# Local attention of layer 1: the scores of two heads on two row groups of TensorE, queries stored once, scores and shifts by pairs

## The chip, the cores and the metric

The kernel runs on all eight cores of one Trainium2 chip. Each core has TensorE (PE in the profile, its weight loads PEld), VectorE (DVE), ScalarE (ACT), GpSimd (POOL) and the DMA queues (SP issues them). The metric is the device time of one execution in microseconds, which is that of the slowest core. All work is in float32, in which one matmul of the program shows as two records in the trace, two passes one after the other, while a transpose shows as one.

## The reference

Two blocks, each an attention and a feed-forward part, are computed for a batch of 2 sequences of 1024 tokens and 128 channels. The change is in the second part of the second block, a small transformer of depth 2 with local attention. What it computes, cut to what matters:

```python
def _layer(x, wqkv, qs, ksc, wo, lg, lb, w1, b1, w2, b2):
    h = shift_token(x)
    q, k, v = split(h @ wqkv)                  # 8 heads of 64
    q, k = l2norm(q) * qs, l2norm(k) * ksc
    q, k = rotary_xpos(q, k)
    o = local_attention(q, k, v)               # each query sees its window of 64 and the one before
    x = x + o @ wo
    ...                                        # token shift, layer norm, GELU feed-forward
for l in range(2):
    x = _layer(x, ...)
```

In `local_attention` the scores are `8 * q @ k.T`, masked to `i - 64 <= j <= i`, followed by a softmax and the product with v.

## The kernel before

The program is written engine by engine, stage after stage; a barrier ends each stage, and semaphores order the engines inside it. Each core computes a few query tiles of 128 rows of one sequence. The early stages (expert feed-forward, pruned attention of layer 0, the delta rule) take some 838 us; then two layers of the local attention follow, each a short preparation, `window_stage`, a token shift, a norm and the feed-forward part. `window_stage` is the only function that the change touches. It runs twice, with `QT = 3` tiles in each run.

A tile `t` of `window_stage` goes as follows. `m.hT` holds the tokens transposed. PE projects them to queries, keys and values (`project`, L1669). ScalarE squares queries and keys (`square`, L1768), VectorE sums the squares (`norm`, L1841) and makes the rotary products (`products`, L1846 to L1859), GpSimd takes the inverse root (L1637) and scales (L1643). PE turns queries and keys (`turn_qk`, L1677), and ScalarE copies them out of PSUM: `take_queries` (L1778) into `m.qT_t`, `take_keys` (L1783) into `m.kwin`, which holds the 64 keys before the tile and the tile's 128, for two heads in each column block: the even head in partitions 0 to 63, the odd one in 64 to 127. `m.qT_t` has a block for every head, with that head's 64 partitions filled and the other 64 zero, so that a matmul over all 128 partitions picks one head. GpSimd writes the zeros once in each run (L1646, L1648).

Then come the heads. `scores(t, h)` (L1685) is a matmul of 128 rows and 192 columns into one of two PSUM banks (`SB + h % 2`). `shift(t, h)` on VectorE (L1875) adds the mask and finds the row's extreme, `exp(t, h)` on ScalarE (L1788) makes the probabilities, PE turns them (`turn_probs`, L1704), VectorE copies the turned ones of even heads (L1888) and ScalarE those of odd heads (L1799), and `values` (L1711) multiplies with v. The score of head n stands two heads ahead of the turn of head n − 2 and three ahead of the values of head n − 3. At the end VectorE divides by the sums (L1897, L1898), PE turns the result (L1732) and projects it (`wo`, L1738), and VectorE adds it to the residual (L1908, L1911).

The work for tile t + 1 (projections, squares, norms, products, turns, copies) is written between the heads of tile t, at fixed steps of the loops over `n` in each engine's `turn`; this order is by hand and no scheduler alters it. On VectorE the products of queries stand at n = 6 and those of keys at n = 8. The first two scores of tile t + 1 stand ahead of tile t's output projection.

Of the kernel before, what the change touches and what calls it, by code (L numbers as in the profile page):

```python
# [11 lines left out]
ACT = mybir.ActivationFunctionType  # L12
# [4 lines left out]
P = 128  # L17
# [22 lines left out]
DEPTH, H2, HD2, WIN = 2, 8, 64, 64  # L40
INNER = H2 * HD2
HID = int(D * 4 * 2 / 3)
HCH = [(0, 128), (128, 128), (256, HID - 256)]
KW = WIN + P
# [3 lines left out]
OWN = NT // SHARE  # L48
# [37 lines left out]
def bcast(ap, *shape):  # L86

    return ap.to_broadcast(list(shape))
# [1519 lines left out]
def window_stage(nc, m, a, l):  # L1608

    with signals(nc, "qkv_done sq_ready ss_ready prod_ready v_ready rot_ready qk_turned qT_ready "  # L1610
                     "kT_ready scores_done shifted probs_ready p_turned evac_a evac_d values_done y_ready "
                     "o_turned oT_ready wo_done hc_ready ch rn_ready window_moved padded bounded "
# [4 lines left out]
            o_turned, oT_ready, wo_done, hc_ready, chs, rn_ready, window_moved, padded, bounded,  # L1617
            terms_ready, loaded, ctx_done, ctx_sq_ready, ctx_v_ready, ctx_ss_ready, ctx_terms, ctx_prod,
            ctx_bounded, ctx_rn, ctx_rot, ctx_turned, ctx_kT, exp_loaded):
        HD = HD2 // 2  # L1620

        QB, OB, VB, TB, SB, YB = 0, 1, 2, 3, 5, 7
        pairs = m.qT_t.rearrange("p (a b) q -> p a b q", b=2)
        with nc.Block() as block:
# [6 lines left out]
            def _(pool):  # L1631
# [28 lines left out]
                for t in range(QT - 1):  # L1660
                    rotate(t + 1)

                    pool.wait_ge(scores_done, t * H2 + H2)
                    nc.gpsimd.tensor_copy(m.kwin[:, :, 0:WIN], m.kwin[:, :, P:KW]).then_inc(window_moved, 1)

            @block.tensor
            def _(pe):
                def project(t, j):
                    nc.tensor.matmul(m.ps[:, QB + j, :], m.hT[:, (t + 1) * P:(t + 2) * P],  # L1669
                                     m.wqkv[:, j * INNER:(j + 1) * INNER], start=True,  # L1670
                                     stop=True).then_inc(qkv_done, 1)
# [10 lines left out]
                def scores(t, h):  # L1682
                    if h >= 2:
                        pe.wait_ge(shifted, t * H2 + h - 1)
                    nc.tensor.matmul(m.ps[:, SB + h % 2, 0:KW], m.qT_t[:, h, :], m.kwin[:, h // 2, :], start=True,  # L1685
                                     stop=True).then_inc(scores_done, 1)

                def first_scores(t):
                    pe.wait_ge(qT_ready, t * 2 + 2)
# [3 lines left out]
                    scores(t, 1)  # L1693

                def turn(t, more):
# [46 lines left out]
                for bank, j in ((OB, 1), (VB, 2)):  # L1742
                    nc.tensor.matmul(m.ps[:, bank, :], m.hT[:, 0:P], m.wqkv[:, j * INNER:(j + 1) * INNER], start=True,
                                     stop=True).then_inc(ctx_done, 1)
# [14 lines left out]
                pe.wait_ge(padded, 2)  # L1759
                first_scores(0)  # L1760
                for t in range(QT):
                    turn(t, t + 1 < QT)

            @block.scalar
            def _(act):
# [63 lines left out]
                act.wait_ge(padded, 2)  # L1829
# [4 lines left out]
                for t in range(QT):  # L1834
                    turn(t, t + 1 < QT)

            @block.vector
            def _(dve):
# [12 lines left out]
                def products(t, j):  # L1851
                    def table(i, a, b):
                        return bcast(m.rope[:, 2 * j + i, t + 1:t + 2, a:b], P, H2, b - a)
# [8 lines left out]
                def context():  # L1862
# [4 lines left out]
                           lambda i, a, b: bcast(m.rope[:, 2 + i, 0:1, a:b], P, H2, b - a), m.ctx_rot, m.ctx_rot2, ctx_terms)  # L1867
# [3 lines left out]
                def shift(t, h):  # L1871
                    if h >= 4:
                        dve.wait_ge(p_turned, t * H2 + h - 3)
                    dve.wait_ge(scores_done, t * H2 + h + 1)
                    nc.vector.tensor_tensor_reduce(m.pw[:, h % 4, P - WIN:2 * P], m.ps[:, SB + h % 2, 0:KW],  # L1875
                                                   m.band[:, t, :], 1.0, 3.0e38,
                                                   ALU.add, ALU.min, m.nmaxw[:, h:h + 1]).then_inc(shifted, 1)

                def turn(t, more):
                    for n in range(2, H2 + 3):  # L1880
                        if n < H2:
                            shift(t, n)
                        h = n - 2
# [21 lines left out]
                    hv = m.hc[:, t, :]  # L1905
                    if t < QT - OWN:
# [13 lines left out]
                for t in range(QT):  # L1920
                    turn(t, t + 1 < QT)
# [168 lines left out]
def share_buffers(m):  # L2090
# [49 lines left out]
    m.qT_t, m.ow, m.oT = part("yT", KE + 5 * INNER, H2, P), part("yT", KE + 2 * INNER, INNER), part("yT", KE + 3 * INNER, INNER)  # L2140
# [63 lines left out]
def batch_row(nc, m, a, out, x_in, early_in, late_in, tables_in, result_ready, x_out):  # L2204
# [28 lines left out]
    for l in range(0, DEPTH):  # L2233
# [3 lines left out]
        window_stage(nc, m, a, l)  # L2237
# [118 lines left out]
```

## Time and profile before

| what | us |
|---|---|
| three runs | 1017.39, 1019.78, 1019.87 |
| median | 1019.78 |
| span of the profiled execution, slowest core (3) | 1016.8 |
| spans of the eight cores | 1007.4 to 1016.8 |
| first layer's window stage, first to last tile, core 3: starts of the scores | 857.51, 875.87, 894.57 |
| second layer's: starts of the scores | 945.33, 964.14, 982.95 |

The device time of the profiled execution itself is not among the three runs; its span is what can be set beside them. The page's first part gives the busy time of each engine over the whole span (PE 84%), which says little about one stage: a tile is read from the timeline, where each row has the start, the length, the engine and line, the operation, and in brackets how long the engine was idle before it and what ended that. Matmuls overlap in the pipeline, so the distance from one start to the next is the time a matmul costs, not the length in its row.

### The profile page before, as it was taken

The page shows a single profiled execution, that of the slowest core. Times are in us where ns is not written, and L with a number is a line of the kernel's source. Part 1 is how long each engine was busy: PE and PEld are TensorE (multiplying, and loading weights), DVE is VectorE, ACT ScalarE, POOL GpSimd, SP SyncE. Part 2 cuts the span into 40 slices and gives each one's busy share as a digit, 9 for nine tenths or more (in the row PEclk, how much of TensorE's full clock was granted, in tenths as well). Part 3 has the DMA queues.
Part 4 walks back from the last instruction along what each step waited for, and adds up shares of the span by engine and source line. Part 5 has one row for each costly group of instructions (what it writes and reads, how often), then busy time and mean ns, then how long its engine had stood idle before and what let it go on. Part 6 is the DMA issues. An engine that isn't in the chain of part 4 may idle for free. (4 is left out here: it accounts for less than half of the span.)

```text
span 1016.8 us, 15007 instructions; the slowest of 8 cores (1007.4 to 1016.8 us)
## 1 busy us (share of the span) xinstructions
PE 854.2 (84%) x5059; PEld 582.6 (57%) x5059; DVE 639.6 (63%) x1972; ACT 472.2 (46%) x1095; POOL 140.0 (14%) x116
## 2 busy tenths in 40 slices
PE   4859787667999999999999755999999966876895
PEld 2423222244666666666666443988888953763684
DVE  4459999889555555555555177688788724645452
ACT  1069999743555565555655053122211014533452
POOL 1300000254000000000000004122233003302320
PEclk9977878678999999999999975899999956878787
DMA  5000000000000000000000001000000000002000
GB/s 118 9 22 21 22 21 11 1 8 2 8 2 8 2 8 9 2 9 1 9 1 2 0 1 67 1 1 1 2 1 1 1 0 26 1 1 92 0 1 6
DMA packets 10859, 12.70 MB, mean 12 GB/s; under 512 B 3136, under 2 KB 8128, under 8 KB 10784
## 3 DMA queue, kind: packets, MB, share of 16 engines
q1 hardware_dynamic: 10784, 11.75, 4.0%
q8 instruction: 41, 0.67, 0.3%
q14 instruction: 34, 0.28, 0.1%
HBM read 11.61 MB, written 0.13 MB: 12 GB/s over the span
## 5 line engine op out<-in xcount | busy, mean ns | idle before, releaser
L663 PE MATMUL ps<-kT,qT 128*128 128x512 f32 (+3 forms) x384 | 150.8, 506 | 10.0 <-DVE nmax L763 8.0
L763 DVE CUSTOM_DVE_ANT_0 prob<-ps,pen 128x256 f32<-128x256 f32 (+7 forms) x128 | 96.5, 757 | 79.5 <-PE ps L663 76.8
L850 ACT ACTIVATE prob<-prob,nmax 128x256 f32<-128x256 f32 (+7 forms) x128 | 98.7, 771 | 40.6 <-DVE nmax L763 38.3
L288 ACT ACTIVATE yT<-pen,cand 128x1024 bf16<-128x1024 f32 (+1 forms) x124 | 114.1, 924 | 0.6
L683 PE MATMUL ps<-ident,prob 128*128 128x128 f32 x576 | 89.6, 283 | 5.0 <-ACT pT L862 2.7
L663 PEld LDWEIGHTS ps<-kT,qT 128*128 128x128 f32 x384 | 64.8, 198 | 46.1 <-issue 31.3
L700 PEld LDWEIGHTS ps<-pT,v 128*64 128x64 f32 x1152 | 63.3, 138 | 45.0 <-issue 43.8
L683 PEld LDWEIGHTS ps<-ident,prob 128*128 128x128 f32 x576 | 66.2, 143 | 34.5 <-issue 26.9
L700 PE MATMUL ps<-pT,v 128*64 128x128 f32 x1152 | 78.4, 281 | 7.7 <-DVE pT L775 4.5
L862 ACT ACTIVATE pT<-ps 128x512 f32<-128x512 f32 (+2 forms) x96 | 52.3, 544 | 35.0 <-PE ps L683 34.1
L775 DVE COPY pT<-ps 128x128 f32<-128x128 f32 (+3 forms) x96 | 46.8, 488 | 34.0 <-PE ps L683 34.0
L314 DVE TENSOR_SCALAR_CACHE_REDUCE yT<-pen,cand 128x640 bf16<-128x640 f32 (+2 forms) x93 | 62.5, 697 | 0.4
L867 ACT ACTIVATE rsums<-ps 128x128 f32<-128x128 f32 x64 | 17.8, 278 | 76.0 <-PE ps L705 76.0
L560 PE MATMUL ps<-hid,pack 128*128 128x512 f32 x36 | 28.9, 898 | 25.8 <-DVE hid L471 25.8
L950 POOL MEMSET wk<- 128x1 f32 x1 | 0.1, 98 | 340.4 <-SPq L947 340.4
L1875 DVE CUSTOM_DVE_ANT_0 yT<-ps,band 128x192 f32<-128x192 f32 x48 | 17.1, 356 | 44.0 <-PE ps L1685 43.9
L1372 ACT ACTIVATE pT<-ps,dec 128x128 f32<-128x128 f32 x64 | 18.3, 368 | 54.0 <-PE ps L1244 54.0
L1387 ACT ACTIVATE vw<-ps 128x128 f32<-128x128 f32 x16 | 4.4, 278 | 78.4 <-PE ps L1289 78.4
L787 DVE TENSOR_TENSOR yT<-ps,rsums 128x128 f32<-128x128 f32 x64 | 18.3, 286 | 34.5 <-ACT rsums L867 34.3
L1266 PE MATMUL ps<-silu,prob 128*128 128x128 f32 x256 | 35.1, 288 | 4.8 <-DVE silu L1420 4.6
L645 PE MATMUL ps<-xnT,wst 128*128 128x512 f32 x64 | 31.9, 625 | 7.0 <-PEq L65 7.0
L1266 PEld LDWEIGHTS ps<-silu,prob 128*128 128x128 f32 x256 | 31.6, 196 | 8.5 <-DVE silu L1420 7.2
(374 smaller groups left out, 1756.4 us busy)
## 6 DMA issues: line engine op xcount, KB each, us to landing
pack<-in_packs SPq DMA_DIRECT2D x9, 256.0 KB, 2.6
wst<-in_qkv_packs SPq DMA_DIRECT2D x8, 192.0 KB, 2.3
wqkv<-in_wqkv SPq DMA_DIRECT2D x2, 768.0 KB, 5.1
srelu<-in_rope SPq DMA_DIRECT2D x2, 512.0 KB, 3.4
w<-in_w SPq DMA_DIRECT2D x2, 341.0 KB, 2.9
xp<-in_x SPq DMA_DIRECT2D x1, 512.0 KB, 4.0
wprojT<-in_wprojT SPq DMA_DIRECT2D x1, 512.0 KB, 3.8
wo<-in_wo SPq DMA_DIRECT2D x2, 256.0 KB, 6.7
```

Of the source, the lines that this page charges most:

```text
L288: nc.scalar.activation(m.junk[:, joff(t):joff(t) + P * (t + 1)], m.pen[:, t, 0:P * (t + 1)], ACT.Sign, bias=m.candf[:, i:i + 1], scale=-1. ...
L314: n = self.add(nc.vector.tensor_scalar(m.junk[:, joff(t):joff(t) + P * (t + 1)], m.pen[:, t, 0:P * (t + 1)], m.candf[:, i:i + 1], 0.0, ALU ...
L560: ins = nc.tensor.matmul(m.ps[:, 6 + half, :], m.pack[:, s, 2 * P:3 * P], m.hid[:, half, :], start=False, stop=False, skip_group_check=True)
L645: nc.tensor.matmul(m.ps[:, 2 * j + half, :], m.wst[:, j * P:(j + 1) * P], m.xnT[:, half * HALF:(half + 1) * HALF], start=True, stop=True). ...
L663: ins = nc.tensor.matmul(m.ps[:, SB[h] + a // HALF, 0:b - a], m.qT[:, h, t * P:(t + 1) * P], m.kT[:, a:b], start=True, stop=True)
L683: ins = nc.tensor.transpose(m.ps[:, GB[g % 2], (k - k0) * P:(k - k0 + 1) * P], m.prob[:, u % 4, k * P:(k + 1) * P], m.ident[:])
L700: nc.tensor.matmul(m.ps[r, bank, 0:P], m.v[:, k, r], m.pT[:, h, k, :], start=(k == 0), stop=(k == t))
L763: nc.vector.tensor_tensor_reduce(m.prob[:, u % 4, 0:w], m.psf[:, SB[h] * HALF:SB[h] * HALF + w], m.pen[:, t, 0:w], 1.0, 3.0e38, ALU.add, A ...
L775: nc.vector.tensor_copy(m.pT[:, u % 2, k0:k1, :].rearrange("p k q -> p (k q)"), m.ps[:, GB[1], 0:(k1 - k0) * P]).then_inc(evac_d, 1)
L850: nc.scalar.activation(m.prob[:, u % 4, 0:w], m.prob[:, u % 4, 0:w], ACT.Exp, bias=m.nmax[:, u % 4:u % 4 + 1], scale=-1.0, accum_out=m.esu ...
L862: nc.scalar.activation(m.pT[:, u % 2, k0:k1, :].rearrange("p k q -> p (k q)"), m.ps[:, GB[0], 0:(k1 - k0) * P], ACT.Copy).then_inc(evac_a, 1)
L1266: ins = nc.tensor.matmul(bank(k + g)[:, h, :], lhs[:, g * G + h, :], rhs[:, g * G + h, :], start=True, stop=True)
```

## The change

The queries of a pair of heads are stored once, in the layout of the keys: `m.qT_t` shrinks from 8 blocks to 4, one copy of 128 partitions replaces two of 64, and GpSimd's zeros go, with the semaphore `padded`. `scores(t, pair)` makes both heads' scores by two matmuls of 64 partitions each, on partitions 0 to 63 and 64 to 127, into the two banks; the pair signals once. A pair waits for both shifts of the pair before. VectorE's shifts come in twos, at even n. A new argument `first` is 0 in the only call. `PAIRS2` is 4.

```diff
-                def scores(t, h):
-                    if h >= 2:
-                        pe.wait_ge(shifted, t * H2 + h - 1)
-                    nc.tensor.matmul(m.ps[:, SB + h % 2, 0:KW], m.qT_t[:, h, :], m.kwin[:, h // 2, :], start=True,
-                                     stop=True).then_inc(scores_done, 1)
+                def scores(t, pair):
+
+                    if pair:
+                        pe.wait_ge(shifted, t * H2 + 2 * pair)
+                    for h in range(2):
+                        r = slice(h * HD2, (h + 1) * HD2)
+                        ins = nc.tensor.matmul(m.ps[:, SB + h, 0:KW], m.qT_t[r, pair, :], m.kwin[r, pair, :], start=True,
+                                               stop=True)
+                    ins.then_inc(scores_done, 1)
...
-                        if n < H2:
-                            scores(t, n)
+                        if n < H2 and n % 2 == 0:
+                            scores(t, n // 2)
...
-                    for j in range(2):
-                        r = slice(j * HD2, (j + 1) * HD2)
-                        nc.scalar.activation(pairs[r, :, j, :], m.ps[r, TB, :].rearrange("p (a q) -> p a q", a=4), ACT.Copy
-                                             ).then_inc(qT_ready, 1)
+                    nc.scalar.activation(m.qT_t, m.ps[:, TB, :].rearrange("p (a q) -> p a q", a=PAIRS2),
+                                         ACT.Copy).then_inc(qT_ready, 1)
...
-                    dve.wait_ge(scores_done, t * H2 + h + 1)
+                    dve.wait_ge(scores_done, t * PAIRS2 + h // 2 + 1)
...
-                        if n < H2:
+                        if n < H2 and n % 2 == 0:
                             shift(t, n)
+                            shift(t, n + 1)
...
-                nc.gpsimd.memset(pairs[HD2:P, :, 0, :], 0.0).then_inc(padded, 1)
-                pool.wait_ge(padded, 1)
-                nc.gpsimd.memset(pairs[0:HD2, :, 1, :], 0.0).then_inc(padded, 1)
-                pool.wait_ge(padded, 2)
```

PE in the first tile of a layer, from the first score to the score of head 4, before. Names are tiles: `yT` holds turned queries and probabilities, `pen` the keys, `xv` the tokens, `ps` is PSUM.

```order
L1685 MATMUL ps<-pen,yT 128x192 x3
L1704 MATMUL ps<-ident,yT 128x128 x2
L1669 MATMUL ps<-wqkv,xv 128x512
L1685 MATMUL ps<-pen,yT 128x192
L1704 MATMUL ps<-ident,yT 128x128 x2
L1669 MATMUL ps<-wqkv,xv 128x512
L1711 MATMUL ps<-yT 128x64 x2
L1685 MATMUL ps<-pen,yT 128x192
```

PE at the same place in the changed kernel, from the first pair to pair 2:

```order
L1684 MATMUL ps<-pen,yT 128x192 x4
L1703 MATMUL ps<-ident,yT 128x128 x2
L1665 MATMUL ps<-wqkv,xv 128x512
L1703 MATMUL ps<-ident,yT 128x128 x2
L1665 MATMUL ps<-wqkv,xv 128x512
L1710 MATMUL ps<-yT 128x64 x2
L1684 MATMUL ps<-pen,yT 128x192 x2
```

The score of head 3 has moved ahead of the turn of head 0, and that of head 5 stands with that of head 4.

VectorE in the first tile, from the shift of head 6 to the end of the second products, before (a shift is two rows; L1888 copies turned probabilities, L1846 to L1859 are products):

```order
L1875 ISA yT,nmaxw<-ps,band 128x192
L1875 ISA nmaxw 128x1
L1888 COPY yT<-ps 128x256
L1846 TENSOR_TENSOR pen<-ps,srelu 128x512
L1847 TENSOR_TENSOR pen<-ps,srelu 128x8x32
L1848 TENSOR_TENSOR pen<-ps,srelu 128x8x32
L1859 TENSOR_TENSOR pen<-pen 128x512
L1875 ISA yT,nmaxw<-ps,band 128x192
L1875 ISA nmaxw 128x1
L1888 COPY yT<-ps 128x256
L1846 TENSOR_TENSOR pen<-ps,srelu 128x512
```

VectorE there in the changed kernel:

```order
L1870 ISA yT,nmaxw<-ps,band 128x192
L1870 ISA nmaxw 128x1
L1870 ISA yT,nmaxw<-ps,band 128x192
L1870 ISA nmaxw 128x1
L1884 COPY yT<-ps 128x256
L1841 TENSOR_TENSOR pen<-ps,srelu 128x512
L1842 TENSOR_TENSOR pen<-ps,srelu 128x8x32
L1843 TENSOR_TENSOR pen<-ps,srelu 128x8x32
L1854 TENSOR_TENSOR pen<-pen 128x512
L1884 COPY yT<-ps 128x256
L1841 TENSOR_TENSOR pen<-ps,srelu 128x512
```

The shift of head 7 has moved ahead of the copy of head 4 and of the first products; the copy of head 6 still stands behind the first products.

## Rows read from the trace of the kernel before

**Rows 1.** The page's first line: span, instructions, spread of the cores.

```profile
span 1016.8 us, 15007 instructions; the slowest of 8 cores (1007.4 to 1016.8 us)
```

**Rows 2.** Timeline of PE, first layer's first tile: start, length, engine, line, operation.

```profile
857.51 2.44 PE L1685 MATMUL ps<-pen,yT 128*128 128x192 f32 x6 [1.24 <-ACT pen L1783]
...
863.97 0.55 PE L1685 MATMUL ps<-pen,yT 128*128 128x192 f32 x2
864.35 0.38 PE L1704 MATMUL ps<-ident,yT 128*128 128x128 f32 x2
...
865.43 0.55 PE L1711 MATMUL ps<-yT 128*128 128x64 f32 x4
865.82 0.54 PE L1685 MATMUL ps<-pen,yT 128*128 128x192 f32 x2
...
871.10 0.44 PE L1704 MATMUL ps<-ident,yT 128*128 128x128 f32 x2 [1.40 <-ACT yT L1788]
...
873.96 1.11 PE L1677 MATMUL ps<-ident,pen 128*128 128x128 f32 x4 [0.58 <-POOL pen L1643]
...
875.87 1.62 PE L1685 MATMUL ps<-pen,yT 128*128 128x192 f32 x4
```

**Rows 3.** Timeline of VectorE, same tile: shifts of heads 4, 6, 7, end of products.

```profile
864.67 0.36 DVE L1875 CUSTOM_DVE_ANT_0 yT<-ps,band 128x192 f32<-128x192 f32 x1 [1.60 <-PE ps L1685]
...
867.50 0.36 DVE L1875 CUSTOM_DVE_ANT_0 yT<-ps,band 128x192 f32<-128x192 f32 x1
...
870.11 0.35 DVE L1875 CUSTOM_DVE_ANT_0 yT<-ps,band 128x192 f32<-128x192 f32 x1
...
872.09 0.69 DVE L1859 TENSOR_TENSOR pen<-pen 128x512 f32<-128x512 f32 x1
```

**Rows 4.** Timeline of all engines, first layer: turn of queries and keys, their copies.

```profile
854.24 2.03 PE L1677 MATMUL ps<-ident,pen 128*128 128x128 f32 x8 [4.81 <-POOL pen L1643]
...
855.43 1.21 ACT L1778 ACTIVATE yT<-ps 64x512 f32<-64x512 f32 x2 [5.58 <-PE ps L1677]
...
856.66 0.60 ACT L1783 ACTIVATE pen<-ps 128x512 f32<-128x512 f32 x1
...
875.17 0.60 ACT L1783 ACTIVATE pen<-ps 128x512 f32<-128x512 f32 x1 [0.55 <-PE ps L1677]
```

**Rows 5.** Busy time by stretch, last tile: stretch, length, PE, PEld, DVE, ACT, POOL, clock.

```profile
897.97:902.60 4.63, 4.63 (x40) 4.45 (x39) 2.37 (x11) 3.18 (x12) 0.00 (x0) 1.00 0.01 4
```

**Rows 6.** Timeline of PE in the delta stage: matmuls of 128 and 32 rows.

```profile
703.37 0.39 PE L1308 MATMUL ps<-state,wcT 128*128 128x128 f32 x2
703.59 1.95 PE L1266 MATMUL ps<-pen,hid 128*128 128x128 f32 x16
705.47 0.48 PE L1318 MATMUL ps<-vnew,v 32*128 32x128 f32 x2
705.88 0.28 PE L1244 MATMUL ps<-ffnT 96*128 96x128 bf16 x2
```

**Rows 7.** Timeline of PE in the attention of layer 0: values on 64-column groups.

```profile
302.07 1.88 PE L645 MATMUL ps<-xnT,wst 128*128 128x512 f32 x4
303.88 1.75 PE L700 MATMUL ps<-pT,v 128*64 128x128 f32 x28
305.46 0.39 PE L705 MATMUL ps<-ident,rsum 128*64 128x128 f32 x4
```

**Rows 8.** Timeline of all engines at the third tile's start: turn and key copy.

```profile
891.54 1.90 PE L1677 MATMUL ps<-ident,pen 128*128 128x128 f32 x8
...
893.88 0.60 ACT L1783 ACTIVATE pen<-ps 128x512 f32<-128x512 f32 x1
```

**Rows 9.** Groups by line, first layer: GpSimd's first instruction after the memsets.

```profile
L1652 POOL TENSOR_SCALAR rs<-rs 128x8 f32<-128x8 f32 x1 | 0.2, 242 | 2.5 <-DVE rs L1864 2.5
```

**Rows 10.** Busy time by stretch, second layer's second tile, cores 1 and 3.

```profile
959.41:976.13 16.72, 14.85 (x90) 12.19 (x91) 10.43 (x33) 9.38 (x27) 5.60 (x5) 0.90 0.00 1
...
964.14:982.95 18.81, 17.39 (x92) 14.77 (x91) 10.61 (x33) 9.51 (x27) 5.60 (x5) 0.77 0.00 1
```

More of the change, by code:

```diff
@@ L40 @@
 DEPTH, H2, HD2, WIN = 2, 8, 64, 64
+PAIRS2 = H2 // 2
 INNER = H2 * HD2
@@ L1620, in window_stage @@
         HD = HD2 // 2
+        NQ = QT - first
         QB, OB, VB, TB, SB, YB = 0, 1, 2, 3, 5, 7
-        pairs = m.qT_t.rearrange("p (a b) q -> p a b q", b=2)
         with nc.Block() as block:
@@ L1659, in _ @@
                 rotate(0)
-                for t in range(QT - 1):
+                for t in range(NQ - 1):
                     rotate(t + 1)
-                    pool.wait_ge(scores_done, t * H2 + H2)
+                    pool.wait_ge(scores_done, t * PAIRS2 + PAIRS2)
                     nc.gpsimd.tensor_copy(m.kwin[:, :, 0:WIN], m.kwin[:, :, P:KW]).then_inc(window_moved, 1)
@@ L1668, in project @@
                 def project(t, j):
-                    nc.tensor.matmul(m.ps[:, QB + j, :], m.hT[:, (t + 1) * P:(t + 2) * P],
+                    nc.tensor.matmul(m.ps[:, QB + j, :], m.hT[:, (first + t + 1) * P:(first + t + 2) * P],
                                      m.wqkv[:, j * INNER:(j + 1) * INNER], start=True,
@@ L1692, in first_scores @@
                     scores(t, 0)
-                    scores(t, 1)
                 def turn(t, more):
@@ L1742, in _ @@
                 for bank, j in ((OB, 1), (VB, 2)):
-                    nc.tensor.matmul(m.ps[:, bank, :], m.hT[:, 0:P], m.wqkv[:, j * INNER:(j + 1) * INNER], start=True,
+                    nc.tensor.matmul(m.ps[:, bank, :], m.hT[:, first * P:(first + 1) * P], m.wqkv[:, j * INNER:(j + 1) * INNER], start=True,
                                      stop=True).then_inc(ctx_done, 1)
@@ L1758, in _ @@
                 turn_qk(0)
-                pe.wait_ge(padded, 2)
                 first_scores(0)
-                for t in range(QT):
-                    turn(t, t + 1 < QT)
+                for t in range(NQ):
+                    turn(t, t + 1 < NQ)
             @block.scalar
@@ L1833, in _ @@
                 exp(0, 1)
-                for t in range(QT):
-                    turn(t, t + 1 < QT)
+                for t in range(NQ):
+                    turn(t, t + 1 < NQ)
             @block.vector
@@ L1852, in table @@
                     def table(i, a, b):
-                        return bcast(m.rope[:, 2 * j + i, t + 1:t + 2, a:b], P, H2, b - a)
+                        return bcast(m.rope[:, 2 * j + i, first + t + 1:first + t + 2, a:b], P, H2, b - a)
                     dve.wait_ge(sq_ready, t * 2 + 2)
@@ L1866, in context @@
                     rotary(m.ps[:, OB, :].rearrange("p (h d) -> p h d", h=H2),
-                           lambda i, a, b: bcast(m.rope[:, 2 + i, 0:1, a:b], P, H2, b - a), m.ctx_rot, m.ctx_rot2, ctx_terms)
+                           lambda i, a, b: bcast(m.rope[:, 2 + i, first:first + 1, a:b], P, H2, b - a), m.ctx_rot, m.ctx_rot2, ctx_terms)
                     dve.wait_ge(ctx_terms, 1)
@@ L1904, in turn @@
                     dve.wait_ge(wo_done, t + 1)
-                    hv = m.hc[:, t, :]
-                    if t < QT - OWN:
+                    hv = m.hc[:, first + t, :]
+                    if first + t < QT - OWN:
                         nc.vector.scalar_tensor_tensor(out=hv, in0=m.ps[:, OB, 0:P], scalar=m.live[:, 0:1], in1=hv,
@@ L1919, in _ @@
                 shift(0, 1)
-                for t in range(QT):
-                    turn(t, t + 1 < QT)
+                for t in range(NQ):
+                    turn(t, t + 1 < NQ)
 def shift_stage(nc, m, first):
@@ L2139, in share_buffers @@
     m.pw, m.pwT = part("yT", KE, 4, 2 * P), part("yT", KE + 4 * INNER, 2, 2, P)
-    m.qT_t, m.ow, m.oT = part("yT", KE + 5 * INNER, H2, P), part("yT", KE + 2 * INNER, INNER), part("yT", KE + 3 * INNER, INNER)
+    m.qT_t, m.ow, m.oT = part("yT", KE + 5 * INNER, PAIRS2, P), part("yT", KE + 2 * INNER, INNER), part("yT", KE + 3 * INNER, INNER)
     m.ctx_sq, m.ctx_n = part("yT", KE - 5 * INNER, INNER), m.rs8[:]
@@ L2236, in batch_row @@
         layer_prepare_stage(nc, m)
-        window_stage(nc, m, a, l)
+        window_stage(nc, m, a, l, 0)
         shift_stage(nc, m, first)
```

11 lines of the change are left out of this document (5 added, 6 removed).

## The prediction

> **What bounds the kernel now.** I read the page first: the time of a run is that of its slowest core, and the slowest of the eight spans 1016.8 us [rows 1]. The change touches one function, the window stage, which runs once in each of the two layers and goes through three query tiles of 128 rows in each. So the question is what a tile costs and what ends it, and for that I read the timeline of the first layer's stage on all engines, tile by tile.
>
> In the first two tiles three engines take turns. PE works through the heads: at full clock a head's score takes 0.38 us (863.97 to 864.35), the transposes of a head's probabilities and one projection 1.08 (864.35 to 865.43), a head's values 0.39 (865.43 to 865.82) [rows 2]. VectorE shifts each score, and between the shifts it makes the rotary products for the *next* tile. Its run from the shift of head 6 (867.50) to the end of the second products (872.09 + 0.69 = 872.78) has no hole: shift 6, copy 4, products 0, shift 7, copy 6, products 1, 5.28 us together [rows 3]. Behind that GpSimd scales the products, PE turns them (it waits 0.58 us for GpSimd at 873.96), ScalarE copies queries and keys, and only then do the next tile's scores start, at 875.87 [rows 2, 4]. So the end of products 1 sets the next tile; PE's own 1.40 us hole at 871.10, where it waits for the exponential of head 7, whose shift stands behind products 0, lies beside that chain [rows 2, 3]. The last tile has no projections and no products: PE is busy 4.63 of 4.63 us there, and PE is the bound [rows 5].
>
> **The change part by part.** *Two heads on two row groups.* Before, 48 heads each stream 192 columns through all 128 rows, half of them zeros. Now 24 pairs each do two matmuls of 64 rows. No matmul of two 64-row groups is in the trace, so I bound it. From below: the attention of layer 0 runs its values on two 64-column groups, and 28 such passes of 128 columns take 1.58 us (303.88 to 305.46), 0.056 each, while two full passes of 128 columns take 0.22 (703.37 to 703.59), 0.11 each [rows 6, 7]. There two groups do run side by side. From above: they run one after the other, 2 × 0.38 = 0.76. I take side by side, 0.38 for both heads, since the column groups are the nearest rows and the mechanism is the same array cut the other way.
>
> Leaving the full array has a price, and the trace has it for 32 rows: the state update of the delta stage takes 0.41 us for two passes of 128 columns (705.47 to 705.88) against 0.22 in the full array, and the 16 passes ahead of it end 0.10 late (703.59 to 705.47 is 1.88, and 16 × 0.11 is 1.78). Together 0.29 us for going in and out [rows 6]. The change goes in and out once for each pair, as the scores stand between 128-row transposes and values. So a pair costs 0.38 + 0.29 = 0.67 us where two heads cost 0.76: 0.09 saved, not half. The bounds are 0.38 (64 rows need no switch) and 0.76 + 0.29 = 1.05 (switch, and no overlap).
>
> [...]
>
> *What of it is on the path.* In tiles 1 and 2 of a layer PE's work counts up to the shift of head 4, from which VectorE's chain runs. Five heads stood ahead of that shift (5 × 0.38 = 1.90 us); now three pairs stand there, the third without its way out (3 × 0.67 less some 0.15 = 1.86). Zero. The pairs add one wait: both score banks are written at once, so pair 1 waits for shift 1, not shift 0. In the first tile nothing stands between, and PE, then at half clock (1.2 of 2.4 GHz; 857.51: six passes in 2.44 us, against 0.19 for one at full clock), idles for the two shifts [rows 2]. I make that 0.5 us; score 3, two such passes of 0.3 to 0.4, is then already done, which gives it back. Zero again. Later pairs have two transposes and two values ahead of them, 1.2 us, against 1.0 for the two shifts: no wait. Queued behind a waiting pair on PE are transposes whose probabilities are a pair old.
>
> *Shifts by pairs.* Shift 7 moves ahead of copy 4 and products 0. The run from shift 6 to the end of products 1 has the same six pieces in another order, so it stays 5.28 us. Its start, shift 6, came 2.83 us after shift 4 (864.67 to 867.50) [rows 3]; now it waits for pair 3, which stands after a way out (0.2), two transposes, a projection and two values (0.22 + 1.08 + 2 × 0.39) and pair 3 itself with its way in (0.5), 2.8 us. Zero. PE's 1.40 us hole at head 7's transposes goes, but copy 6 still stands behind products 0 on VectorE, and values 6 need it: the hole moves two heads on, about 1.5 us, and PE then waits the longer for GpSimd, about 1.7 us where it waited 0.58. Nothing is gained there, as the next tile starts from products 1.
>
> *Queries stored once.* The two copies of 64 partitions (1.21 us together) become one of 128, which costs what the key copy of that shape costs, 0.60 [rows 4]. That shortens the path only where the keys wait for ScalarE. First tile: the turn of the keys ends at 854.24 + 2.03 = 856.27, and the key copy starts at 856.66, when the queries are through; with 0.10 from turn to copy, as at 875.17, it starts at 856.37: −0.29. Second tile: the keys wait for PE (0.55) anyway: 0. Third tile: the turn ends at 891.54 + 1.90 = 893.44, the copy starts at 893.88 and could at 893.54: −0.34 [rows 4, 8]. Sum −0.63 a layer.
>
> *Zero padding.* Two memsets of GpSimd at the stage's start go. GpSimd then waits 2.5 us for VectorE's sums of squares [rows 9]: nothing is gained, and if that cover were missing it would be about 1 us a layer. The new argument for the first tile is 0 in both layers and changes nothing.
>
> *Last tile.* PE bound: three of its pairs are in the loop, 3 × 0.09 = −0.27; the first overlaps the wait for the output projection's input.
>
> **Sum:** −0.63 − 0.27 = −0.90 us a layer. I take the second layer as the first, −1.8 in all: the span goes from 1016.8 to 1015.0. The profiled execution's own time is not among the runs shown; its span lies 0.6 under the fastest of them (1017.39) and 3.0 under their median, 1019.78, and set against the median the forecast is 1018.0. The measurement tells about 0.3%, 3.1 us, from no change; this forecast lies within it.
>
> **The rivals.**
> *The pairs don't run side by side* (the change doesn't do what it says). Then a pair costs 1.05, not 0.67, and 24 × 0.38 = 9.1 us come on top, in all tiles, since each pair is on the way to shift 4, to shift 6, or in PE's bound tile: 1018.0 + 9.1 = 1027, slower. For it: no 64-row matmul is in the trace, and each product has two passes that must follow one another. Against: the column groups of [rows 7]. It decides the sign as soon as more than half of the second head is exposed. 0.10.
>
> *64-row groups switch without the price*. The 0.29 goes for some 23 of the 24 pairs, −6.7: 1011. For it: the rows are of 32 rows, not 64. Against: the 64-column groups leave the same gap (302.07 to 303.88 is 1.81 us for four passes of 512 columns, two of which take the projection's 1.08 − 0.22 = 0.86) [rows 7]. 0.07. The Trainium skill, "TensorEngine Tiling (Array Packing)", section Theoretical Speedup, gives up to 2x for a contraction of 64 or less; a pair at half of two heads would be this case, and [rows 6] speak against it here.
>
> *The clock.* Core 1's second tile in layer 1 took 16.72 us at a mean granted clock of 0.90, core 3's 18.81 at 0.77 (a mean of stretches at 2.4 and at 1.2 GHz) [rows 10]: 2.1 us for one tile between cores that do the same work. In the changed kernel PE's work is shorter and its holes at the end of a tile are about 1.2 us longer (1.5 + 1.7 for 1.40 + 0.58). If one or two of the four tiles with a successor on the slowest core get a lower clock by as much, that is +2.1 or +4.2: 1020 to 1022; from three on it is slower. If one or two get core 1's clock: 1016 or 1014. I give 0.13 to the first and 0.17 to the second; the slowest core has the low clock at its tile ends already, so it can gain as easily as lose.
>
> **How the numbers follow.** Forecast 0.53, no overlap 0.10, no switch price 0.07, clock lower 0.13, clock higher 0.17. The range leaves out the two rivals at the ends (0.17) and goes from two tiles at the better clock (1013.8, taken as 1013.5) to two at the worse (1022.2, taken as 1022.5). Faster by over 0.3% (under 1016.7): no price 0.07, clock higher 0.15, and 0.05 for the forecast's own spread, 0.27. Slower (over 1022.8): no overlap 0.10, three or more tiles at a low clock 0.05, and 0.02, 0.17. Within: 0.56.
>
> **What would show it.** The two matmuls of a pair start within some 10 ns of each other; a gap of about 0.1 us stands before and after each pair, and a pair takes 0.67 us from what precedes it to what follows. The first two tiles keep their 18.4 and 18.7 us to within 0.5; PE's hole before head 7's transposes is gone and one before values 6 is there. The last tile is 0.3 shorter. The key copy follows its turn by 0.1 us in every tile. It is wrong if the tiles with products get shorter or longer by over 1 us, which would mean that products 1 doesn't set the next tile, or that the clock moved.

## The result and the profile after

The changed kernel took 1029.18 us (median of four runs, 1027.08 to 1050.75), the kernel before beside it 1018.61 (four runs, 1017.39 to 1019.87): a ratio of 1.0092, 95% interval 1.0071 to 1.0113. It is slower by 0.9%, and 6.7 us above the upper end of the predicted range. (In some executions of any kernel the cores of one die, or of both, run at a lower clock throughout, as in that of 1050.75; the ratio here leaves it out.)

The page's first line, after, answers to [rows 1]:

```profile
span 1028.5 us, 14993 instructions; the slowest of 8 cores (1012.9 to 1028.5 us)
```

Where the 11.7 us went is read from the busy time by stretch, one stretch for each tile, from the first score of a tile to that of the next, and in the last tile to the end of its residual. The columns are stretch, length, busy time of PE, PEld, DVE, ACT and POOL, mean granted clock of PE, DMA share, GB/s. The kernel before, core 3 (five of its six tiles; the sixth is in [rows 10]):

```profile
857.51:875.87 18.36, 16.30 (x83) 12.62 (x83) 10.18 (x32) 8.91 (x26) 5.60 (x5) 0.78 0.00 0
875.87:894.57 18.70, 16.61 (x91) 14.33 (x91) 10.51 (x33) 9.61 (x28) 5.60 (x5) 0.81 0.00 1
894.57:908.77 14.20, 12.08 (x84) 10.81 (x84) 5.71 (x24) 6.39 (x22) 0.00 (x0) 0.93 0.00 1
945.33:964.14 18.81, 16.48 (x82) 12.87 (x83) 10.17 (x32) 8.91 (x26) 5.60 (x5) 0.77 0.00 0
...
982.95:998.51 15.56, 13.45 (x84) 12.18 (x84) 5.74 (x24) 6.71 (x22) 0.00 (x0) 0.83 0.01 2
```

The changed kernel, core 4, all six tiles, and ahead of the first layer's last tile the 3.6 us before it:

```profile
857.48:875.43 17.95, 14.27 (x83) 9.73 (x83) 9.87 (x32) 8.13 (x26) 5.60 (x5) 0.86 0.00 0
875.43:893.24 17.81, 14.87 (x90) 10.97 (x91) 10.21 (x33) 8.51 (x27) 5.60 (x5) 0.90 0.00 1
...
889.60:893.20 3.60, 1.73 (x14) 1.25 (x13) 1.79 (x4) 1.25 (x3) 1.38 (x2) 1.00 0.00 0
893.24:914.84 21.60, 19.47 (x84) 15.98 (x84) 5.54 (x24) 6.45 (x22) 0.00 (x0) 0.50 0.00 1
951.24:970.53 19.29, 15.97 (x82) 10.82 (x83) 9.86 (x32) 8.02 (x25) 5.60 (x5) 0.77 0.01 1
970.53:988.87 18.34, 15.40 (x92) 11.32 (x91) 10.21 (x33) 8.72 (x27) 5.60 (x5) 0.87 0.00 1
988.87:1009.03 20.16, 18.03 (x84) 14.56 (x84) 5.54 (x24) 6.44 (x22) 0.00 (x0) 0.58 0.00 1
```

The four tiles with a successor take 73.39 us where they took 74.68, 1.3 less. The two last tiles take 41.76 where they took 29.76, 12.0 more. What remains of the 11.7, about 1 us, stands behind the second layer's last tile. (This sets the slowest core of one execution beside the slowest of the other, core 4 beside core 3.)

The first layer's last tile runs at 1.2 GHz from end to end (clock 0.50), though PE is busy in 19.47 of its 21.60 us. The clock was up until 0.03 us before it. On core 3 of the same execution it was still up when the tile began and fell 2.4 us before its end, and the tile took 15.44:

```profile
888.04:903.48 15.44, 12.50 (x84) 9.77 (x84) 5.48 (x24) 6.17 (x22) 0.00 (x0) 0.92 0.00 1
```

Over the sixteen last tiles of the eight cores: in the seven where the clock fell less than 0.1 us before the tile, it came up after 13.6 us or not at all, and the tile took 20.16 to 21.60; in the eight where it fell 4.0 to 4.5 us before the tile, it came up after 2.4 to 2.8, 15.60 to 17.17. In the kernel before twelve last tiles start at the low clock, and it is up within 3.8 us in each. The slowest cores are those that have one or two of the long tiles.

PE's timeline of the changed kernel, core 4, at a pair at full clock, in the holes at the end of the first tile, and at two pairs of the last tile:

```profile
863.51 0.56 PE L1710 MATMUL ps<-yT 128*128 128x64 f32 x4
864.00 0.59 PE L1684 MATMUL ps<-pen,yT 64*128 64x192 f32 x4
864.52 0.44 PE L1703 MATMUL ps<-ident,yT 128*128 128x128 f32 x2
864.80 1.02 PE L1665 MATMUL ps<-wqkv,xv 128*128 128x512 f32 x2
...
870.87 1.10 PE L1710 MATMUL ps<-yT 128*128 128x64 f32 x8 [0.82 <-DVE yT L1884]
...
873.98 0.66 PE L1673 MATMUL ps<-ident,pen 128*128 128x128 f32 x4 [1.56 <-POOL pen L1644]
...
893.24 1.01 PE L1684 MATMUL ps<-pen,yT 64*128 64x192 f32 x4 [0.36 <-issue]
...
899.38 1.01 PE L1684 MATMUL ps<-pen,yT 64*128 64x192 f32 x4
900.32 0.69 PE L1703 MATMUL ps<-ident,yT 128*128 128x128 f32 x2
```

A pair stands 0.10 us late behind the values (0.49 from start to start, where they take 0.39 in [rows 2]), takes 0.52 from its start to the start of the transposes, and the transposes take 0.06 more than in the full array (0.28 for 0.22): 0.68. At half clock it takes 0.94 (899.38 to 900.32). VectorE's run, answering to [rows 3]:

```profile
864.75 0.36 DVE L1870 CUSTOM_DVE_ANT_0 yT<-ps,band 128x192 f32<-128x192 f32 x1 [3.43 <-PE ps L1684]
...
867.52 0.36 DVE L1870 CUSTOM_DVE_ANT_0 yT<-ps,band 128x192 f32<-128x192 f32 x1 [0.60 <-PE ps L1684]
...
872.11 0.69 DVE L1854 TENSOR_TENSOR pen<-pen 128x512 f32<-128x512 f32 x1
```

From shift 6 to the end of products 1 it is 872.80 − 867.52 = 5.28 us, as before.

### The profile page after: what moved, and what is told of

Its sections match the earlier page's. It is cut to its first block and busy times, and to the rows that moved or that the text cites. A ratio compares the mean times of both kernels' runs of the same rounds, so it can differ in the third digit from the quotient of the medians.

```text
span 1028.5 us, 14993 instructions; the slowest of 8 cores (1012.9 to 1028.5 us)
## 1 busy us (share of the span) xinstructions
PE 861.2 (84%) x5059; PEld 578.2 (56%) x5059; DVE 637.8 (62%) x1972; ACT 467.0 (45%) x1089; POOL 138.0 (13%) x112
## 5 line engine op out<-in xcount | busy, mean ns | idle before, releaser
L868 ACT ACTIVATE rsums<-ps 128x128 f32<-128x128 f32 x64 | 17.7, 277 | 75.2 <-PE ps L706 75.2
L1870 DVE CUSTOM_DVE_ANT_0 yT<-ps,band 128x192 f32<-128x192 f32 x48 | 15.3, 355 | 50.8 <-PE ps L1684 50.8
L1373 ACT ACTIVATE pT<-ps,dec 128x128 f32<-128x128 f32 x64 | 18.2, 367 | 54.0 <-PE ps L1245 54.0
L1710 PEld LDWEIGHTS ps<-yT 128*128 128x128 f32 x192 | 31.5, 231 | 11.5 <-DVE yT L1884 7.0
```

Source lines behind the costliest of these rows:

```text
L1710: ins = nc.tensor.matmul(m.ps[:, YB, h * HD2:(h + 1) * HD2], m.pwT[:, h % 2, k, :], m.va[:, t + k, h * HD2:(h + 1) * HD2], start=(k == 0), ...
```

## The experiments

Theory A: the loss sits in the last tiles, where matmuls on 64-row groups leave the clock low that the tile started with. Theory B: the order by pairs does it, or the many ways into and out of the row groups. Most intervals of the whole times are wide in these runs, so the lengths and clocks of the tiles carry the verdicts; where a ratio is given, its interval stands behind it. "The clock rises after" counts from the tile's first score.

**Row groups alone, in the order of before** (head by head, queries stored once).

```diff
-nc.tensor.matmul(m.ps[:, SB + h % 2, 0:KW], m.qT_t[:, h, :], m.kwin[:, h // 2, :], ...)
+r = slice(h % 2 * HD2, (h % 2 + 1) * HD2)
+nc.tensor.matmul(m.ps[:, SB + h % 2, 0:KW], m.qT_t[r, h // 2, :], m.kwin[r, h // 2, :], ...)
```

> The kernel before in its order, head by head, but each score as one matmul of 64 rows from queries stored once: no pairs, 48 ways out of the full array and back instead of 24, nothing side by side. Theory A: last tiles at 1.2 GHz on the slowest cores as with pairs, 20 us or more; plus 0.29 us for each of 16 heads in the two last tiles (4.6 us) and more in the others: 1030 to 1040. Rival B (order by pairs to blame): full clock in the last tiles, 16 to 18 us with the 8 x 0.29 = 2.3 us of switches, time 1022 to 1027.

Ratio 1.033 (1.018 to 1.049); at best it took 1052.74 us, over the 1030 to 1040 expected. Core 6, PE's timeline at one head, and the last tile by stretch:

```profile
871.39 0.59 PE L1680 MATMUL ps<-pen,yT 64*128 64x192 f32 x2
871.91 0.44 PE L1699 MATMUL ps<-ident,yT 128*128 128x128 f32 x2
```

```profile
902.13:926.63 24.50, 22.46 (x85) 17.49 (x84) 6.02 (x24) 6.66 (x22) 0.00 (x0) 0.50 0.00 1
```

Thirteen of sixteen last tiles run wholly at 1.2 GHz, 24.5 us each; the other three, 15.6 to 16.0, have the clock up within 2.1 us. Row groups without any pairing are enough, though this kernel goes in and out of them twice as often. And one head takes the 0.52 us (871.39 to 871.91) that a pair takes in the changed kernel: the second head of a pair costs nothing, which shows that two groups do run side by side.

**The order by pairs alone** (scores through all 128 rows, zero padded, two copies of the queries).

```diff
-ins = nc.tensor.matmul(m.ps[:, SB + h, 0:KW], m.qT_t[r, pair, :], m.kwin[r, pair, :], ...)
+ins = nc.tensor.matmul(m.ps[:, SB + h, 0:KW], m.qT_t[:, 2 * pair + h, :], m.kwin[:, pair, :], ...)
```

> The changed kernel in its order by pairs, but with the scores on all 128 rows from zero-padded queries (two query copies, memsets back). Theory A, the 64-row pairs keep PE at 1.2 GHz through the last tile: the last tile goes back to 13.5 to 16.1 us on every core (the changed kernel has 20.2 and 21.6 on its slowest), time 1017 to 1020. Rival B, the order by pairs does it (PE's hole moved to the tile's end lets the clock fall at the last tile's start, where it stays): last tiles of 20 us remain on some cores, time 1026 to 1030.

Ratio 1.0066 (0.9935 to 1.0197). The clock rises after 2.0 or 4.1 us in all sixteen last tiles; they take 16.0 or 18.4, and 16.1 was the most expected. Core 4, the last tile up to its rise and from there to its next fall:

```profile
894.82:898.85 4.03, 4.03 (x16) 4.03 (x16) 0.94 (x5) 1.58 (x5) 0.00 (x0) 0.50 0.00 0
898.90:909.05 10.15, 7.80 (x59) 6.70 (x58) 4.26 (x18) 4.14 (x16) 0.00 (x0) 1.00 0.01 2
```

The order alone makes no tile of 20 us here; but in none of these tiles did the clock fall just at the start (2.7 us ahead at the latest), so the start in the changed kernel is not tested by this run. And 16.0 with 2 us of low clock isn't the old tile either (15.3 to 15.4, with 1.8 to 2.0): the order costs something by itself.

**The switch alone**: the kernel above, with a matmul of one column on 64 rows ahead of each pair.

```diff
+nc.tensor.matmul(m.ps[:, SB, KW:KW + 1], m.qT_t[0:HD2, 2 * pair, :], m.kwin[0:HD2, pair, 0:1], ...)
```

> As e1_full_rows, with a matmul of 64 rows and one column ahead of each pair, whose result nobody reads: the 24 ways out and back are there, the scores stream through all 128 rows as before. Theory A1, the switches alone keep the clock low: last tiles of 20 us as in the changed kernel, 1027 to 1033. Theory A2, that the pairs stream side by side on half the rows each, so that PE does less in the tile, is what counts: last tiles at full clock, 15 to 17 us with 4 x 0.4 us of switches, time 1021 to 1026.

Ratio 1.0219 (1.0026 to 1.0413). The clock rises after 2.9 to 3.9 us in all sixteen last tiles, which take 18.2 to 18.7 (15 to 17 expected); in eight of them it had fallen 0.3 to 0.5 us ahead of the first score, not far from the start of the long tiles. As many ways in and out as in the changed kernel, and the clock comes up: the switches only cost their time.

**Row groups except in the last tile**: padded queries and 128 rows there, everything else as changed.

```diff
+if t == NQ - 1:
+    ins = nc.tensor.matmul(m.ps[:, SB + h, 0:KW], m.qT_pad[:, 2 * pair + h, :], m.kwin[:, pair, :], ...)
+    continue
```

> Pairs on two row groups in the two tiles with a successor, as in the changed kernel, but in the last tile of each layer the pair's two scores go through all 128 rows with zero padding (compact and padded queries are both kept; the padding is written once). Theory A (64-row scores keep TensorE at 1.2 GHz through the last tile; that alone is the loss): the first two tiles stay as in the changed kernel, 17.8 to 19.4 us; the clock rises within 4 us of the last tile's start on every core, the last tiles take 13.5 to 17 us where the changed kernel has 20.2 to 21.6 on its slowest core, the six tiles together 102 to 107 us, and the time is that of the kernel before within 0.3 %. Theory B (the order by pairs keeps the clock low): the last tiles stay at 20 us and more, the time at 0.9 % over the kernel before.

Ratio 1.0021 (0.9953 to 1.0090): no different from the kernel before within the interval. The first two tiles take 17.8 to 19.5 us, as in the changed kernel, and in eight last tiles the clock again falls less than 0.15 us ahead of the first score, so the start is the same; now it rises after 3.3 to 3.4. Core 4, split at the rise:

```profile
889.62:893.00 3.38, 3.38 (x13) 3.38 (x14) 0.66 (x5) 1.38 (x5) 0.00 (x0) 0.50 0.00 0
893.10:906.35 13.25, 9.89 (x72) 8.36 (x70) 4.73 (x20) 4.73 (x17) 0.00 (x0) 1.00 0.00 1
```

This is the closest comparison: same start, same order, and only the scores of the last tile on 64 or on 128 rows decide between 16.7 us and 20.2 to 21.6. PE was busy 3.38 of 3.38 us here ahead of the rise, and as fully in the first 3.41 us of the long tile on core 4 of the changed kernel, where no rise came.

**More work in the last tile**: three useless full-array matmuls of 512 columns in the changed kernel's last tile.

```diff
+if not more and n <= 4:
+    nc.tensor.matmul(m.ps[:, QB, :], m.hT[:, 0:P], m.wqkv[:, 0:INNER], start=True, stop=True)
```

> The changed kernel with three useless matmuls of 128 rows and 512 columns into a bank that nobody reads, at the places in the last tile where the other tiles have their projections: 3 x 0.86 us more PE work in each last tile at 2.4 GHz, 1.7 each at 1.2. Theory A in the form that the clock, not the work, is the loss: PE rises to 2.4 GHz inside the last tile, which gets shorter in spite of the added work, 20.2 to 21.6 down to 17 to 18.5 on the slowest cores; time 1021 to 1025. If the last tile is long for another reason (waits, the pairs themselves), it gets longer by 2.6 to 5 us in each layer: 1033 to 1039.

Ratio 1.0108 (0.9922 to 1.0294). In the nine last tiles that start with the fall, the clock now rises after 6.7 to 6.8 us, and they take 19.91 to 19.95, more than the 17 to 18.5 expected. Core 0, up to the rise and behind it:

```profile
903.62:910.38 6.76, 6.76 (x23) 4.52 (x24) 1.97 (x10) 1.93 (x8) 0.00 (x0) 0.50 0.00 0
910.45:920.60 10.15, 8.80 (x60) 6.45 (x59) 3.28 (x13) 3.84 (x15) 0.00 (x0) 1.00 0.01 2
```

Work was added and the tile got shorter by 0.2 to 1.6 us: what the changed kernel lacks there is clock.

**Each pair issued twice** in the changed kernel.

```diff
-for h in range(2):
-    ins = nc.tensor.matmul(...)
+for twice in range(2):
+    for h in range(2):
+        ins = nc.tensor.matmul(...)
```

> The changed kernel with the two 64-row matmuls of each pair issued a second time with the same operands, behind the first: as many ways into and out of the row groups as before, but more columns streamed. If what the ways in and out cost were all (0.29 us a pair as predicted), a pair costs 0.32 us more at full clock, 0.64 at half, 24 of them in a layer: the first two tiles of a layer some 1.3 to 2.5 us longer each. Theory A in the form that 64-row streams don't bring the clock up, however many columns they have: the last tiles still run at 1.2 GHz throughout where they start there, 22.5 to 24.5 us. If the work of TensorE in columns were what is missing, the clock would rise inside them, and they would take 17 to 19 us although they have more work.

The profiled execution took 1031.74 us; whole times are not compared. The clock rises after 1.3 to 1.4 us in all sixteen last tiles, 17.4 us each, and at full clock a pair takes 0.33 us more (0.85 from start to start). A layer has 12 pairs, not the 24 of the expectation. Core 4, the last tile up to the rise and behind it:

```profile
898.18:899.50 1.32, 1.32 (x9) 1.14 (x8) 0.00 (x0) 0.60 (x1) 0.00 (x0) 0.50 0.04 12
899.60:913.10 13.50, 10.95 (x86) 8.67 (x84) 5.20 (x23) 5.77 (x21) 0.00 (x0) 1.00 0.00 0
```

In this run the clock had fallen 2.1 us ahead of the tile and not at its start, so the long tiles of the changed kernel are not its fair comparison. The run with row groups alone is nearer: in its thirteen low tiles the clock had fallen 2.1 to 2.4 us ahead, and with single streams on the same two groups it did not come up in 24.5 us. Here it came up while the first pair was streamed twice. So theory A in its strict form, that 64-row streams don't bring the clock up, falls as far as this comparison goes; the two runs differ in the order of the heads as well.

**The changed kernel once more.**

> The changed kernel once more, on the same chip and in the same minutes as the two kernels beside it. Theory A: on some cores the last tile of a layer again runs at 1.2 GHz throughout and takes 20 to 21.6 us, on others the clock rises inside it and it takes 15.5 to 17.2; the time is 0.7 to 1.2 % over the kernel before. If the first profile was a chance, no last tile is over 18 us and the time is within 0.3 %.

The kernel before took 1030.73 us at best beside this run, so the whole times are not compared. On the six cores that reach 2.4 GHz in these tiles, nine of twelve last tiles take 20.15 to 21.60; core 1:

```profile
901.28:922.88 21.60, 19.47 (x84) 15.98 (x84) 5.54 (x24) 6.49 (x22) 0.00 (x0) 0.50 0.00 1
```

The same 21.60, the same 19.47 busy: not a chance of the first profile.

**The clock held up ahead of the last tile**: the changed kernel with useless full-array matmuls of 320 columns in PE's holes at the tile ends, into columns that nothing reads, and nothing in the last tile.

```diff
+def fill(count):
+    for _ in range(count):
+        nc.tensor.matmul(m.ps[:, SB, KW:512], m.hT[:, 0:P], m.wqkv[:, 0:512 - KW], start=True, stop=True)
...
+                            if more and n == H2 + 1:
+                                fill(1)
                             values(n - 3)
                     if more:
+                        fill(3)
                         turn_qk(t + 1)
...
                     if more:
+                        fill(1)
                         first_scores(t + 1)
```

> The changed kernel, 64-row pairs in every tile, with useless full-array matmuls of 320 columns in TensorE's holes at the end of the tiles with a successor only: one ahead of values 6, three ahead of the turn of queries and keys, one ahead of the next tile's first scores. Nothing is added in the last tile. Theory A (the loss is a clock that falls just ahead of the last tile and doesn't rise in it): with the tile ends filled the clock is at 2.4 GHz when the last tile starts; if it then stays there, the last tiles take 14 to 15 us instead of 20.2 to 21.6, tiles 2 some 16.9, and the time is 0.3 to 0.6 % under the kernel before. If 64-row pairs also pull a clock down that was up, the last tiles take 17 to 21 us and the time is within 0.3 % of the kernel before, or over it.

The whole times are not compared here either. In the profile, tiles 2 take 16.38 us on all cores, wholly at 2.4 GHz, and all last tiles start at it and take 15.44 to 15.91 (14 to 15 expected). Core 0, tile 2, the last tile up to the fall, and PE's holes in the last tile:

```profile
872.12:888.50 16.38, 15.89 (x102) 11.42 (x101) 10.16 (x33) 8.53 (x27) 5.60 (x5) 1.00 0.00 1
888.50:900.90 12.40, 10.43 (x77) 7.99 (x76) 5.20 (x23) 5.47 (x22) 0.00 (x0) 1.00 0.01 1
```

```profile
888.50 0.59 PE L1688 MATMUL ps<-pen,yT 64*128 64x192 f32 x4
...
891.79 0.66 PE L1714 MATMUL ps<-yT 128*128 128x64 f32 x4 [0.49 <-DVE yT L1892]
...
894.16 0.66 PE L1714 MATMUL ps<-yT 128*128 128x64 f32 x4 [0.21 <-DVE yT L1892]
...
896.54 0.66 PE L1714 MATMUL ps<-yT 128*128 128x64 f32 x4 [0.20 <-DVE yT L1892]
...
900.20 0.66 PE L1738 MATMUL ps<-ident,yT 128*128 128x128 f32 x4 [1.02 <-DVE yT L1902]
```

A clock that is up stays up through all four pairs and falls behind them: the pairs don't pull it down. But at full clock the way from the first score to the turned output is 11.70 us (888.50 to 900.20), and in the kernel before it was 10.66, on core 3:

```profile
894.57 0.89 PE L1685 MATMUL ps<-pen,yT 128*128 128x192 f32 x4 [0.69 <-ACT yT L1778]
...
905.23 0.66 PE L1732 MATMUL ps<-ident,yT 128*128 128x128 f32 x4 [1.02 <-DVE yT L1898]
```

The holes of 0.49, 0.21 and 0.20 us point to a cause: the values of even heads wait for VectorE's copy, which now stands behind both shifts of a pair. The next run tests it.

**That copy between the two shifts**, in the kernel just shown.

```diff
                         if n < H2 and n % 2 == 0:
                             shift(t, n)
-                            shift(t, n + 1)
                         ...                        # the copy of head n - 2
+                        if n < H2 and n % 2 == 0:
+                            shift(t, n + 1)
```

> The kernel with 64-row pairs and filled tile ends, and VectorE's copy of an even head's turned probabilities put between the two shifts of a pair instead of behind both. Theory C (besides the clock, the order by pairs costs time in the last tile, since values of an even head wait for a copy that now stands behind two shifts: holes of 0.49 and 0.2 us in the changed kernel's last tile at full clock): the holes ahead of the even heads' values go, and the last tile gets 0.4 to 1 us shorter than in the kernel with filled ends alone. Rival: the second shift then comes later and the next pair waits for it instead; the last tile is the same within 0.2 us.

The last tiles take 14.48 to 14.70 us on all cores; tiles 2 stay at 16.38. Core 2:

```profile
891.98 0.60 PE L1688 MATMUL ps<-pen,yT 64*128 64x192 f32 x4
...
895.08 0.66 PE L1714 MATMUL ps<-yT 128*128 128x64 f32 x4 [0.30 <-DVE yT L1891]
...
897.17 0.66 PE L1714 MATMUL ps<-yT 128*128 128x64 f32 x4
...
902.93 0.66 PE L1738 MATMUL ps<-ident,yT 128*128 128x128 f32 x4 [1.02 <-DVE yT L1903]
```

10.95 us from the first score to the turned output, 0.75 less; the two holes of 0.2 are gone, and the first is 0.30. Of the 1.04 us that the order cost up to there, 0.3 is left, and its cause stays open.

The six tiles on core 2, the slowest, add up to 99.11 us, against 104.44 for the kernel before on core 3 and 115.15 for the changed one on core 4; the spans of these three executions are 1013.2, 1016.8 and 1028.5. The ratio of whole times is 0.9913 (0.9854 to 0.9972), but the kernel before took 1030.73 us or more in every execution beside this run, and 1017.39 to 1019.87 beside the changed kernel, so 0.9% is not shown. The two shortest executions here, 1015.02 and 1015.16, lie 0.2% under 1017.39.

**Filled tile ends without the change, and with full rows in the last tile.** The same filler in the kernel before (two ahead of head 7's transposes, two ahead of the turn, one ahead of the first scores), and in the kernel with full rows in the last tile.

> The kernel before with useless full-array matmuls of 320 columns (into columns of a score bank that nothing reads) in TensorE's holes at the end of the tiles with a successor: two ahead of head 7's transposes, two ahead of the turn of queries and keys, one ahead of the next tile's first scores. If the clock at the tile ends is what separates tiles of 16.7 us from tiles of 18.8 us, the half-clock stretches of these tiles shrink from 7 to 9 us to under 5, and the tiles take 16.5 to 18 us; time 0.2 to 0.5 % under the kernel before. If the filler only stands in the way (0.54 us each at full clock, some of it behind the wait that ends last), the tiles stay at 17.8 to 19 or get up to 1 us longer each, and the time is the same or 0.4 % over.

> The kernel with row groups in the tiles with a successor and full rows in the last tile, with useless full-array matmuls of 320 columns in TensorE's new holes: one ahead of values 6, three ahead of the turn of queries and keys, one ahead of the next tile's first scores. If the clock at the tile ends is worth 2 us a tile, the half-clock stretches of tiles 1 and 2 shrink from 8 to 9 us to under 5 and the tiles take 16.5 to 18 us; the time is then 0.3 to 0.6 % under the kernel before. If not, it is the time of the kernel without the filler, or up to 0.4 % more.

Ratios 0.9976 (0.9902 to 1.0050) and 0.9935 (0.9872 to 0.9999). Tiles 2 run wholly at 2.4 GHz in both, 17.06 and 16.89 us; with row groups in the last tile too they took 16.38. Tiles 1, 17.7 to 19.4 and 18.0 to 19.0, gained nothing, where 16.5 to 18 was expected. The kernel before with filler, core 6, second layer:

```profile
943.86:963.22 19.36, 18.45 (x92) 13.82 (x93) 10.18 (x32) 9.01 (x27) 5.61 (x5) 0.84 0.00 0
963.22:980.28 17.06, 16.15 (x100) 12.85 (x101) 10.38 (x33) 9.29 (x28) 5.61 (x5) 1.00 0.00 1
```

So the clock at the tile ends was worth 1.7 us for this tile in the kernel before as well, where core 3 had 18.81 [rows 10]; core 1, at a mean clock of 0.90, had 16.72 without any filler. With full rows and pairs the last tile takes 15.19 wholly at full clock where the old order takes 13.49: the expectation had no price for the order, and missed this.

## Why the prediction was wrong, point by point

**The pair: right in its total.** 0.68 us where 0.67 was predicted from rows of 32 rows and of column groups. If the two heads stream in 0.38, as assumed, the ways in and out come to 0.30, where 0.29 was predicted; by the pairs issued twice the stream is nearer 0.33 and the ways 0.35. (16 × 0.11 is 1.76, not 1.78; with it the predicted pair is 0.69. And the matmul behind the 32-row one in [rows 6] is bf16 on 96 rows: the window stage is all float32, the whole program is not.) The Trainium skill, "TensorEngine Tiling (Array Packing)", section Key Properties, has the change of mode drain the engine; the 0.10 ahead of a pair and the 0.06 behind it agree. Neither the rival without overlap (1027, near the measured time by chance; with 1.8 us forecast as gain, a fifth of its 9.1 would have turned the sign, not half) nor the one without the switch's price (1011) is what happened.

**The chain of the tiles with a successor: right in the main.** Shift 4 at 864.75 (864.67 before), shift 6 at 867.52 (867.50), products 1 done at 872.80 (872.78). The hole ahead of head 7's transposes is gone, the wait for GpSimd is 1.56 us (some 1.7 predicted), and the new hole ahead of values 6 is 0.82 us, not 1.5. The key copy follows the turn of the keys by 0.03 to 0.11 us in the first layer's three tiles, where 0.1 was forecast; at the third tile's start (turn done at 892.44):

```profile
891.79 0.65 PE L1673 MATMUL ps<-ident,pen 128*128 128x128 f32 x4 [1.56 <-POOL pen L1644]
...
892.55 0.60 ACT L1779 ACTIVATE pen<-ps 128x512 f32<-128x512 f32 x1 [1.68 <-PE ps L1673]
```

The four tiles got 1.3 us shorter together; the queries' single copy was to give 1.26, but the match isn't proof of that term. The clock has a part in it (0.90 in the first layer's second tile, 0.81 before; that tile got 0.9 shorter where 0.5 at most was allowed), and the second layer's first tile got 0.5 longer.

**The last tile: the step that failed, in two terms.** It was taken as PE bound at full clock [rows 5] with −0.27 us. [rows 5] are 4.63 us out of the tile's middle on one core; over all of it PE was busy 12.08 of 14.20 us, and the second layer's last tile, taken as the first's, ran at a mean clock of 0.83 before the change already. The first term is the clock. The rival named it, but only for the four tiles with a successor, at 2.1 us each, from [rows 10]. The last tile stands behind the holes that the change makes longer, and there the price was 6.2 us in the first layer (21.60 on core 4 against 15.44 on core 3) and 4.7 in the second (20.16 against the same). The second term is the order: the wait for the pair's shifts was weighed on PE only. The copies of even heads, queued on VectorE behind both shifts, were not asked about. With the clock up, the last tile's way to the turned output got 1.04 us longer where 0.27 was to be saved; moving the copies gave back 0.75 of that.

**How the clock comes into it.** The Trainium skill, "TensorE: Matmul & The Clock Gate", section "What's actually happening", has the low clock as the idle state, which activity releases. The fall agrees: it follows PE's waits of 0.82 and 1.56 us, and does not come when they are filled. The rise does not, by the profile's measure of activity: PE was busy 19.47 of 21.60 us and the clock stayed at 0.50. The measurement decides: a PE that the profile shows as busy did not bring the clock up here. What the runs show is that in tiles that begin with the fall the clock stayed down for 13.6 us or more with pairs on 64 rows, and came up within 3.4 with 128 rows and within 6.8 with three more matmuls; pairs streamed twice brought it up from a fall 2.1 us ahead. What the chip goes by is left open, and so is why the fall lands just at the tile's start in some tiles and 4.0 to 4.5 us ahead of it in others: no run varied that by itself.

**The sum.** Predicted −1.8; measured on the slowest cores −1.3 in four tiles, +12.0 in two, about +1 behind them. The chance for slower, 0.17, was made of no overlap and of three or more tiles at a low clock; neither is the case that came.

## What to carry to other kernels

A matmul that is cut to a part of the array's rows need not save time: a single head on 64 rows took 0.52 us where one on 128 took 0.38. And look at the granted clock of the stretch it stands in: where PE enters a stretch at the low clock, work on a part of the rows may leave it there, and the price is the whole stretch's, not the matmul's. When work is grouped by twos on one engine, ask for each instruction that now stands behind the second of them who waits for it: here a copy between the shifts gave back 0.75 us in each last tile. Useless matmuls in holes that other engines cause can be worth their place: here they held the clock up and took 1.7 us off a tile of 18.81.

## What the runs showed of the hardware

Two matmuls of 64 rows and 192 columns in float32, on the two row groups, take 0.52 us at full clock from their start to the next instruction, and one alone takes 0.52 too; between full-array work another 0.10 passes ahead of them and 0.06 behind. A last tile with the same instructions took 15.44 us or 21.60 in the same execution, on two cores of one chip, by when the clock had fallen: 2.4 us before the tile's end or 0.03 us before its start. Where it fell at the start, it came back after 3.3 to 3.4 us in the eight tiles with 128-row scores, after 6.7 to 6.8 in the nine with 64-row pairs and three more matmuls, and with 64-row pairs alone after 13.6 us or not within the tile, in seven.
